# A fused normalisation and convolution block: engine loops written out, and the residual addition moved from Pool to DVE

### What does this kernel compute?

```python
def conv(x, w, pad, groups=1): ...          # stride 1, NCHW
def bn(x, g, b, m, v):
    scale = g / sqrt(v + 1e-5)
    return x * scale + (b - m * scale)

def layer(x):                                # x: 16 x 256 x 56 x 56, float32
    t = group_norm(x, 32 groups)             # no affine part
    rep = silu(bn(conv(t, w3, 1), g1, b1, m1, v1) + bn(conv(t, w1, 0), g2, b2, m2, v2))
    y = rep + conv(t, dw7, 3, groups=256) + conv(t, dwk, 3, groups=256)   # both 7 x 7
    return x + silu(bn(y, g3, b3, m3, v3))
```

### Which lines change?

Every engine's program of the depthwise stage becomes 32 written-out steps, and that of the dense stage 16 written-out images. The block of Pool in the dense stage goes away, and its addition stands in DVE's program, behind `rows` and ahead of the second `take_low` of each tile.

```diff
--- before.py
+++ after.py
@@ -232,12 +232,7 @@
 
         def run(eng, step):
 
-            for n in range(4):
-                step(n, n // 2, n % 2, 0, n)
-            with eng.Fori(1, CHUNKS // 4 - 2) as r:
-                for q in range(4):
-                    step(r * 4 + q, r * 2 + q // 2, q % 2, r, q)
-            for n in range(CHUNKS - 8, CHUNKS):
+            for n in range(CHUNKS):
                 step(n, n // 2, n % 2, n // 4, n % 4)
 
         def has(n, last):
@@ -887,10 +882,8 @@
         def images(eng, image):
 
 
-            image(0, True)
-            with eng.Fori(1, B - 1) as b:
-                image(b, True)
-            image(B - 1, False)
+            for b in range(B):
+                image(b, b < B - 1)
 
         def rows_of(t, y0, y1):
 
@@ -957,22 +950,6 @@
                 sp.dma_start(dst.rearrange("a p q -> p (a q)"), rep[1][:, part]).then_inc(out_stored[1], 16)
             sp.wait_ge(out_stored[0], 16 * 2 * B)
             sp.wait_ge(out_stored[1], 16 * (2 * B - 1 + len(LAST_PARTS)))
-
-        @block.gpsimd
-        def _(pool):
-            def add_residual(k, h, b, c):
-
-                pool.wait_ge(f_ready[c], k + 1)
-                pool.wait_ge(xr_loaded[c], k * 16 + 16)
-                nc.gpsimd.tensor_tensor(rep[c][:], rep[c][:], xr[c][:], ALU.add).then_inc(sum_ready[c], 1)
-
-
-            def image(b, more):
-                for h in range(2):
-                    for c in range(CT):
-                        if before := previous(b, h, c):
-                            add_residual(*before)
-            images(pool, image)
 
         @block.tensor
         def _(pe):
@@ -1180,6 +1157,12 @@
                 nc.vector.tensor_tensor(both, strips_of(dwt[c], 0, STEP_ROWS), both, ALU.add
                                         ).then_inc(z_ready[c], 1)
 
+            def add_residual(k, h, b, c):
+
+                dve.wait_ge(f_ready[c], k + 1)
+                dve.wait_ge(xr_loaded[c], k * 16 + 16)
+                nc.vector.tensor_tensor(rep[c][:], rep[c][:], xr[c][:], ALU.add).then_inc(sum_ready[c], 1)
+
             dve.wait_ge(pad_zero, 2 * CT)
 
             for half in range(HALVES):
@@ -1202,6 +1185,8 @@
                             take_low(k, 1 - h, c, 0)
                         pair(b, h, c, 2)
                         rows(b, h, c)
+                        if before:
+                            add_residual(*before)
                         if prepare:
                             take_low(k, 1 - h, c, 1)
                         last_rows(b, h, c)
```

### Where does the old version spend its time?

The page is one execution under the profiler, slowest core; times in us unless marked ns, Lnnn a source line. Parts: engine busy times, 40 slices in busy tenths (PEclk is TensorE's granted clock), DMA queues, the critical chain, the costliest instruction groups (busy, mean ns, idle before and its releaser), DMA issues.

```text
span 1867.8 us, 34097 instructions
## 1 busy us (share of the span) xinstructions
PE 1666.6 (89%) x13256; PEld 1150.0 (62%) x13256; DVE 1633.8 (87%) x2384; ACT 874.0 (47%) x943; POOL 413.1 (22%) x239
## 2 busy tenths in 40 slices
PE   3789779779997599999999999999999999999997
PEld 2789779779996455555555555555555555555554
DVE  5778558567888999999999999999999999999994
ACT  1556446456664444444444444444444444444432
POOL 2323223232331011212121212212121212121121
PEclk9999889899998899999999999999999999999999
DMA  8999797797985433454435453544445443545332
GB/s 178 252 224 279 195 260 204 203 272 194 269 219 180 175 135 144 169 197 161 168 145 208 151 190 139 186 179 175 154 159 206 150 179 139 202 163 187 142 140 102
DMA packets 126105, 344.34 MB, mean 184 GB/s; under 512 B 26819, under 2 KB 93123, under 8 KB 121667
## 3 DMA queue, kind: packets, MB, share of 16 engines
q1 hardware_dynamic: 126018, 343.04, 58.0%
HBM read 239.97 MB, written 103.04 MB: 184 GB/s over the span
## 4 chain that ended last, share of the span: by engine, by line
PE 39%; DVE 22%; issue 5%; DVEq 0%; ACT 0%
PE pair L1003 22%; PE bank L1003 17%; DVE high L1133 4%; DVE mid L1121 3%; DVE high L1124 2%; DVE high L1149 1%; DVE mid L1148 1%; DVE high L1125 1%; DVE high L1180 1%; DVE high L1160 1%; DVE mid L1122 1%; DVE mid L1117 1%; DVE high L1126 1%; DVE high L1162 1%; DVE high L1161 1%
## 5 line engine op out<-in xcount | busy, mean ns | idle before, releaser
L1003 PE MATMUL bank<-high,low 128*128 128x392 f16 x3456 | 593.4, 331 | 39.1 <-DVE high L1133 37.6
L1003 PE MATMUL pair<-high,low 128*128 128x392 f16 x3456 | 591.2, 331 | 24.3 <-issue 23.5
L1003 PEld LDWEIGHTS bank<-high,low 128*128 128x128 f16 x3456 | 335.4, 97 | 289.2 <-issue 47.4
L1003 PEld LDWEIGHTS pair<-high,low 128*128 128x128 f16 x3456 | 334.9, 97 | 272.9 <-issue 30.5
L967 POOL TENSOR_TENSOR high<-high 128x1568 f32<-128x1568 f32 x63 | 243.1, 3859 | 980.2 <-ACT high L1050 980.2
L438 PE MATMUL bank<-high 120*128 120x168 f16 (+3 forms) x4608 | 314.4, 223 | 50.4 <-issue 44.5
L438 PEld LDWEIGHTS bank<-high 120*128 120x128 f16 (+1 forms) x4608 | 308.9, 100 | 55.0 <-issue 46.3
L620 DVE TENSOR_TENSOR high<-pair,high 120x1024 f16<-120x1024 f32 x192 | 234.1, 1220 | 93.9 <-ACT high L512 93.1
L1029 ACT CAST high<-high 128x1218 f16<-128x1218 f32 x128 | 154.5, 1207 | 303.1 <-DVE high L1126 263.0
L512 ACT CAST high<-pair 120x1024 f16<-120x1024 f32 x192 | 194.1, 1011 | 206.4 <-PE pair L416 206.4
L416 PE MATMUL pair<-perm,mid 128*120 128x128 f32 (+1 forms) x1536 | 217.1, 287 | 18.0 <-DVE high L620 12.8
(11 more groups left out here) (105 smaller groups left out, 1123.8 us busy)
## 6 DMA issues: line engine op xcount, KB each, us to landing
low<-in_x SPq DMA_DIRECT2D x32, 1568.0 KB, 18.4
depthwise_out<-high SPq DMA_DIRECT2D x32, 1568.0 KB, 12.0
high<-depthwise_out SPq DMA_DIRECT2D x64, 784.0 KB, 7.0
high<-in_x SPq DMA_DIRECT2D x64, 784.0 KB, 8.2
out<-high SPq DMA_DIRECT2D x63, 784.0 KB, 3.7
high<-band_vectors SPq DMA_DIRECT2D x32, 900.0 KB, 8.8
low<-in_x SPq DMA_DIRECT2D x16, 1624.0 KB, 7.0
mid<-in_x SPq DMA_DIRECT2D x16, 1624.0 KB, 7.4
```

What stands on the lines that cost most here:

```text
L1003: last = nc.tensor.matmul(acc, wt[:, ci, k, dx, zw, c * P:(c + 1) * P], U[h][:, zx, ci, k, :, dx:dx + W], start=(n == 0), stop=(n == 9 * C ...
```

### How fast was the old version?

| what | value |
|---|---|
| time, median of 3 runs | 1871.29 us (1869.8 to 1879.73) |
| the profiled execution's own time, its span | 1869.57 us, 1867.8 us |
| TensorE matmul busy | 1666.6 us, 89% |
| DVE busy | 1633.8 us, 87% |
| ACT, Pool busy | 874.0 us, 413.1 us |
| 1000 to 1300 us (dense): TensorE, DVE, Pool busy | 287.55, 291.77, 59.84 us |
| 180 to 240 us (depthwise, loop): TensorE busy, granted clock, DMA share | 46.84 of 60 us, 0.89, 0.80 |
| 480 to 540 us (depthwise, written out): the same | 56.25 of 60 us, 1.00, 1.00 |
| depthwise, step start to step start on TensorE (L398) over the other three back edges | 257.05 to 286.36, 331.35 to 361.15, 406.15 to 436.25 us |
| depthwise, written out, the same | 512.37 to 527.45 us |
| dense, starts of three halves on TensorE | 1176.46, 1214.41, 1252.49 us; the matmuls of one take 36.47 us |
| instructions fetched (queue q8) | 72 packets, 1.18 MB |

### What did the forecast say?

The prediction took DVE as the dense stage's bound before and TensorE after. From 1871 us it took 55 us (depthwise) and 40 us (dense) to reach 1776 us, 8 in 10 within 1756 to 1808.

### Did it help?

Run time went down by 5.4%.

| | before | after |
|---|---|---|
| time, median | 1873.18 us (1869.8 to 1879.73) | 1772.87 us (1771.65 to 1776.76) |
| span of the profiled execution | 1867.8 us | 1771.4 us |
| start of the first dense matmul | 641.51 us | 584.36 us |
| from there to the end | 1226.3 us | 1187.0 us |

The ratio is 0.9464, 95% interval 0.9433 to 0.9495. Each median is of four runs; with the fourth the kernel before moved from 1871.29 to 1873.18 us. The medians are 100.3 us apart and the spans of the two profiled executions 96.4 us. Of these 96.4 us, 57.1 us lie ahead of the first dense matmul and 39.3 us behind it.

The account below looks back on a forecast made before the run.

Parts of the forecast that it names:

- The pauses at TensorE's back edge: Depthwise loop: four back edges cost about 58 us that written-out steps avoid; 55 us taken as the gain.
- The feared DMA limit: Depthwise stage: the loop's loss comes back as a DMA wait, leaving 1831 us; held at one in ten.
- The 3 us taken off the 58: Depthwise stage: of about 58 us in four back edges only 55 us was taken, as DMA may become the limit.
- DVE bound by Pool's addition: Dense stage: Pool's residual addition stretches one DVE operation from 0.57 to 3.76 us a tile; moving it gains 40 us.
- Which engine bounds then: Dense stage after the move: DVE needs about 17.1 us a tile, below TensorE's 18.2, so TensorE bounds.
- The wait left over: Dense stage: some 0.3 us of TensorE's wait stays, so each of 31 halves gains 1.3 us.
- The predicted chain: Dense stage, fourth product to next half's operand: 1.0, 1.9, 1.7, 1.4 make 6.1 us with handovers, against 6.05 us.
- Late fetching of written-out code: Depthwise stage: each of 20 steps pauses as a back edge does, 16 more pauses of 14.5 us; 2063 us, slower 0.03.

### Why was the prediction right?

The prediction was 1776 us, in a range of 1756 to 1808; the change measured 1772.87 us, from 1873.18. The main cause of the faster time is that it takes away two independent losses: TensorE's pauses at the back edges of its own depthwise loop (57.1 us in the traces), and the DVE operations held up beside Pool's residual addition while DVE was the bound of the dense stage (39.3 us). Writing out TensorE's program of the depthwise stage alone took the kernel to 1811.16 us, from 1874.71 us beside it. Moving the residual addition from Pool to DVE alone, loops kept, took it to 1838.6 us.

**The pauses at TensorE's back edge, put at 55 us.** In the changed kernel the depthwise part (up to the first dense matmul) became 57.1 us shorter. The prediction had read the loss from a step that took 28.68 us where its neighbours took 15.00. The cause lies in the branch of TensorE's own loop: it took 6.9 us in the median and 0.05 us on ACT and DVE. Nine matmuls later came another pause of 4.84 us, and the granted clock was 0.50 (the 1.2 GHz level) from the end of the first pause of 6.18 us until 2.6 us after the second. With the same loop in turns of two steps (about 790 matmuls and weight loads) instead of four (about 1580), the branch took 0.2 us and the kernel 1774.89 us, as fast as written out; the dense loop, with 864 a turn, had 0.2 us too. The bytes of the instruction queue fit this: 0.45 MB less with short turns than written out, 0.20 MB more with long ones. So the short turn was kept, and the long one was fetched anew at each back edge. That the pause is the wait for this fetch is inferred from these bytes and not shown by a run; where between 864 and some 1580 the limit lies was not tried, nor how long the pause would be with DMA idle.

The Trainium skill, "Runtime: NRT & Kernel Launch", section "Instruction fetch mechanics", says that a taken branch whose target lies outside the current window of two pages (a page is 256 instructions) forces a fetch of the target page before the engine goes on, and that TensorE's instruction memory holds 2048 instructions. The trace agrees in kind, with 6.9 us for the long turn. On the length it differs: turns of about 790 and 864 matmuls and weight loads are longer than two pages, and their branches took 0.2 us. The runs decide.

**The feared DMA limit, one chance in ten.** In this rival the loop's loss would have come back as a wait for DMA, at 1831 us. It did not come. The DMA share was 1.01 and the rate up to 285 GB/s, input loads took 20.5 us to land instead of 18.4, and steps still took 15.07 us. The 3 us taken off the 58 for this were not needed.

**DVE bound by Pool's addition, put at 40 us.** The dense part became 39.3 us shorter. Beside each of the first 61 Pool additions of the kernel before, one DVE operation had taken 3.76 to 3.93 us instead of 0.58. With Pool additions put back into the changed kernel, on data that DVE does not touch and with nobody waiting, two DVE operations took 2.11 and 2.22 us instead of 0.58 and 0.57, and the kernel 1956.3 us. So it was Pool's activity as such, and not the chain of handovers. The Trainium skill, "SBUF — State Buffer", section "SBUF: two separate sides", states that DVE and GpSimd share one port pair, locked for a whole instruction, and that a DVE operation with two SBUF inputs and a GpSimd operation that reads SBUF block each other. The traces agree: the stretched DVE operations had two SBUF inputs, and in the kernel before the one shown ended 0.44 us behind Pool's addition; the last two Pool additions of that kernel met only DVE operations with one input from PSUM, begun 0.14 to 0.70 us after Pool's start, and all four took their normal 0.56 us.

**Which engine bounds then.** DVE was predicted at about 17.1 us a tile, under TensorE's 18.2. In the trace DVE was busy 278.56 of 300 us, 17.1 of each 18.37 us, and TensorE 297.54. The bound did change hands.

**The wait left over, put at 0.3 us a half.** The timeline lists a wait of 0.26 us ahead of a half. The predicted chain was the right one: pair, rows, addition, `take_low`, 6.1 us against the 6.05 us of two products. Its four terms as written add up to 6.0 us; the trace has 6.11 us (1205.81 to 1211.92). The cost of this wait was understated. A listed length of TensorE reaches 0.16 us past the start of the next matmul, so from start to start the wait cost 0.42 us. The 36.47 us that were taken for the matmuls of a half hold these 0.16 us; a half without a wait takes 36.31 us. With the addition put behind `take_low` and `last_rows` the wait went, the dense part became 13.1 us shorter, and the kernel took 1760.9 us. The forecast was hardly touched by it: it took off 1.3 us a half for what the wait became shorter, and the halves became 1.28 us shorter.

**What the sum didn't have.** Writing out the dense loop, with the addition on either engine, was worth 1.6 to 1.7 us. With the addition on DVE, one half of each image waited 0.40 us instead of 0.26 when looped. Late fetching of written-out code, the predicted way to a slower kernel at 2063 us, did not occur: from the fifth step on, all took about 15.07 us.

The one clear miss was in an experiment: the added Pool work cost 183 us where 105 were expected. Longer waits of TensorE (4.15 us) were followed by slow matmuls: the next 36 took 8.81 us at a granted clock of 0.69 in one half of each image, and 7.72 us in the other, instead of 6.21. DVE's lost time was counted, and its effect on TensorE's clock was not. By the trace the slow clock is about 2 us of each half; this was not tried apart.

### What carries over to other kernels?

Look for steps of a loop that differ in length on one engine with "issue" ahead of them, and for the duration of the branch itself; the cure is a shorter turn as well as written-out code, and only on the engine whose branch is long. Work given to Pool is not free while DVE is the bound and its operations read two inputs from SBUF: look for DVE operations far above their median beside each Pool operation, and compare that loss (3.2 us here) with what DVE would need to do the work itself (1.7 us). Once an engine takes on new work, place that work behind whatever releases the bound engine: two places further down were worth about 12 us here. Measure a wait of TensorE from start to start, and not by its listed idle time.

### What was not expected of the hardware?

- The same back edge cost 0.2 us or about 14.5 us, by the length of its turn (about 790 or 1580 TensorE instructions), at the same DMA load.
- Pauses of TensorE of 4.15 us and 6.18 us were followed by a lower granted clock (0.69 over 8.81 us; 0.50 over 8.7 us, in which a second pause of 4.84 us lies), and pauses of 1.48 us and 0.26 us were not (1.00).
- Beside Pool's addition, DVE operations with one input from PSUM took their normal 0.56 us, and those with two inputs from SBUF up to 3.93 us.
- 36 dense matmuls are listed with 6.21 us whether they follow a wait or not, and the next ones start 6.05 us after them; a listed wait of 0.26 us cost 0.42 us.
